# First three sequences: time mixing of k and v folded into scaled weights on TensorE

### What does this kernel compute?

```python
xx = jnp.pad(x, ((0, 0), (1, 0), (0, 0)))[:, :-1, :]      # x of the token before
xk = x * time_mix_k + xx * (1.0 - time_mix_k)
xv = x * time_mix_v + xx * (1.0 - time_mix_v)
xr = x * time_mix_r + xx * (1.0 - time_mix_r)
k = jnp.einsum('btc,dc->btd', xk, Wk)
v = jnp.einsum('btc,dc->btd', xv, Wv)
r = jnp.einsum('btc,dc->btd', xr, Wr)
w = -jnp.exp(time_decay)
rwkv = jax.nn.sigmoid(r) * wkv(w, time_first, k, v)       # wkv: a scan over the tokens
return jnp.einsum('btc,dc->btd', rwkv, Wo)
```

### Which lines change?

For sequences 0, 1 and 2, k and v are computed as (mix scaled into the weights) times x plus (keep scaled into the weights) times the shifted x, four matmul calls for each half of the output instead of two. ScalarE scales the weights once, eight activations of 128x256, after the front copy of sequence 0; the scaled weights lie in the tiles `yo` and `xh`, which are first used for their own purpose later, and one wait guards that. For these sequences the scalings of shifted x (`fade`) and the mixes of k and v are gone; r is mixed as before, and sequences 3 to 15 as before. One semaphore for all mixes becomes two.

```diff
-        faded = [sig("faded_" + m, 2) for m in "kvr"]
-        mixed = sig("mixed", 6)
+        FOLDED = 3
+        faded = [sig("faded_k", 2, FOLDED), sig("faded_v", 2, FOLDED), sig("faded_r", 2)]
+        mixed_kv = sig("mixed_kv", 4, FOLDED)
+        mixed_r = sig("mixed_r", 2)
+        folded_w = sig("folded_w", 8)
...
+        folded = (yo, xh)
...
+            def folded_product(dst, weight, m, done):
+
+                for h in range(H):
+                    for part in range(2):
+                        mm = nc.tensor.matmul(dst, weight[:, 2 * part + h, m * P:(m + 1) * P],
+                                              xt1[:, h, 1 - part:1 - part + T],
+                                              start=h == 0 and part == 0, stop=h == H - 1 and part == 1)
+                mm.then_inc(done.sem, 1)
...
+                def project_kv(m, half, src):
+                    if is_folded(a):
+                        te.wait_ge(xt1_ready.sem, xt1_ready.at(a))
+                        te.wait_ge(folded_w.sem, 4 * m + 4)
+                        folded_product(pk[:, half, :], folded[m], half, kvr_done)
+                    else:
+                        te.wait_ge(mixed_kv.sem, mixed_kv.at(a, 2 * m + 2))
+                        product(pk[:, half, :], wa[:, m], half, src, kvr_done)
...
-                        product(pk[:, half, :], wa[:, 0], half, xk, kvr_done)
+                        project_kv(0, half, xk)
...
-                        product(pk[:, half, :], wa[:, 1], half, xv, kvr_done)
+                        project_kv(1, half, xv)
...
                         if on(a):
-                            act.wait_ge(mixed.sem, mixed.at(a))
+                            act.wait_ge(mixed_r.sem, mixed_r.at(a))
+                            if is_folded(a):
+                                act.wait_ge(kvr_done.sem, kvr_done.at(a, 2 * H))
+                            else:
+                                act.wait_ge(mixed_kv.sem, mixed_kv.at(a))
                         act.copy(xt1[:, h, 1:1 + T], pt[:, h, :]).then_inc(xt1_ready.sem, 1)
...
                     copy_front()
-                    fade(0, 0)
-                    fade(0, 1)
+                    if is_first(n):
+                        act.wait_ge(attn_w_in.sem, 16)
+                        for m in range(2):
+                            for part, by in ((0, vec[:, 2 + m]), (1, keep[:, m])):
+                                for h in range(H):
+                                    act.activation(folded[m][:, 2 * part + h, :], wa[:, m, h, :], ACT.Identity,
+                                                   scale=by[:, h:h + 1]).then_inc(folded_w.sem, 1)
                     if on(b):
                         copy_proj()
                         first_tap()
-                    for m in (1, 2):
-                        for h in range(H):
-                            fade(m, h)
+                    for m in range(3):
+                        if m == 2 or not is_folded(n):
+                            for h in range(H):
+                                fade(m, h)
...
-                    mix(n, 0, xk)
                     if on(b):
                         convolve(b)
-                    mix(n, 1, xv)
...
+                    if is_first(g):
+
+                        dve.wait_ge(kvr_done.sem, kvr_done.at(FOLDED - 1, 2 * H))
                     v.tensor_tensor(xh[:], x2t[:], hh[:], ALU.add).then_inc(xh_ready.sem, 1)
```

More of the change, by code:

```diff
@@ L32, with __init__ @@
 class Signal:
-    def __init__(self, sem, per):
-        self.sem, self.per = sem, per
+    def __init__(self, sem, per, begin=0):
+        self.sem, self.per, self.begin = sem, per, begin
     def at(self, seq, n=None):
-        return self.per * seq + (self.per if n is None else n)
+        return self.per * seq + ((self.per if n is None else n) - self.per * self.begin)
     def rises(self, seq, n):
@@ L65, in ps, with sig @@
             return ctx.enter_context(nc.psum_tensor(name, shape, F32))
-        def sig(name, per):
-            return Signal(ctx.enter_context(nc.semaphore(name)), per)
+        def sig(name, per, begin=0):
+            return Signal(ctx.enter_context(nc.semaphore(name)), per, begin)
         vec = sb("vec", [P, NV, H])
@@ L275, in build, with is_folded @@
         front, back = slice(0, HT), slice(HT, T)
+        def is_folded(seq):
+            return isinstance(seq, int) and seq < FOLDED
+        folded = (yo, xh)
         def is_first(seq):
@@ L609, in body @@
                 if on(a):
-                    te.wait_ge(mixed.sem, mixed.at(a, 2))
                     for half in range(H):
@@ L624, in body @@
                 if on(a):
-                    te.wait_ge(mixed.sem, mixed.at(a, 4))
                     for half in range(H):
                         te.wait_ge(k_ready.sem, k_ready.at(a, half + 1))
-                        product(pk[:, half, :], wa[:, 1], half, xv, kvr_done)
+                        project_kv(1, half, xv)
                 if on(g):
@@ L637, in body @@
                 if on(a):
-                    te.wait_ge(mixed.sem, mixed.at(a))
+                    te.wait_ge(mixed_r.sem, mixed_r.at(a))
                     for half in range(H):
@@ L1147, in mix @@
                         v.scalar_tensor_tensor(out=dst[:, h, :], in0=xt1[:, h, 1:1 + T], scalar=vec[:, 2 + m, h:h + 1],
-                                               in1=dst[:, h, :], op0=ALU.mult, op1=ALU.add).then_inc(mixed.sem, 1)
+                                               in1=dst[:, h, :], op0=ALU.mult, op1=ALU.add).then_inc((mixed_r if m == 2 else mixed_kv).sem, 1)
                 def last_sum(halves=range(2)):
```

### What does the profiler show before the change?

The page is one execution under the profiler, slowest core; times in us unless marked ns, Lnnn a source line. Parts: engine busy times, 40 slices in busy tenths (PEclk is TensorE's granted clock), DMA queues, the critical chain, the costliest instruction groups (busy, mean ns, idle before and its releaser), DMA issues. The chain is left out here.

```text
span 955.0 us, 15810 instructions
## 1 busy us (share of the span) xinstructions
PE 875.7 (92%) x4292; PEld 481.6 (50%) x4292; DVE 854.5 (89%) x1581; ACT 722.0 (76%) x1237; POOL 224.2 (23%) x472
## 2 busy tenths in 40 slices
PE   3557999999999999999999999999999999979896
PEld 1233555555545555554555555555555555445543
DVE  6897999999999999999999999999999999967563
ACT  4748697887878788787878788687978878565554
POOL 3470413131141403113140322214131221111100
PEclk9778999999999999999999999999999999999999
DMA  7110100101020100102010020101001010100000
GB/s 215 45 44 1 45 1 5 63 1 67 0 66 0 36 30 0 66 0 66 0 53 13 0 66 0 66 0 66 0 0 66 1 45 1 45 0 23 1 23 22
DMA packets 28788, 29.66 MB, mean 31 GB/s; under 512 B 2106, under 2 KB 28500, under 8 KB 28500
## 3 DMA queue, kind: packets, MB, share of 16 engines
q1 hardware_dynamic: 28756, 29.27, 9.3%
HBM read 20.87 MB, written 8.39 MB: 31 GB/s over the span
## 5 line engine op out<-in xcount | busy, mean ns | idle before, releaser
L1385 DVE SCALAR_TENSOR_TENSOR comb<-ye,rw,comb 128x256 f32<-128x256 f32 x448 | 216.2, 483 | 19.6 <-ACT ye L767 5.4
L767 ACT ACTIVATE ye<-pe 128x512 f32<-128x512 f32 x256 | 151.2, 596 | 106.4 <-PE pe L465 94.5
L465 PE MATMUL pe<-weh,x1l 128*128 128x512 f16 x512 | 194.0, 379 | 0.0
L464 PE MATMUL pe<-wel,x1h 128*128 128x512 f16 x512 | 194.0, 379 | 0.0
L463 PE MATMUL pe<-weh,x1h 128*128 128x512 f16 x512 | 194.0, 379 | 0.0
L461 PE MATMUL pe<-brow,ones 128*128 128x512 f16 x256 | 97.1, 379 | 18.1 <-ACT ye L767 18.1
L416 POOL TENSOR_TENSOR msv<-ms,rms_eps_c 128x2 f32<-128x2 f32 x32 | 10.9, 342 | 408.5 <-ACT sq L787 408.5
L387 POOL TENSOR_TENSOR mo<-st 128x4 f32<-128x4 f32 x32 | 21.7, 678 | 297.5 <-DVE st L1167 193.8
L465 PEld LDWEIGHTS pe<-weh,x1l 128*128 128x128 f16 x512 | 50.0, 98 | 60.5
L464 PEld LDWEIGHTS pe<-wel,x1h 128*128 128x128 f16 x512 | 50.0, 98 | 60.5
L463 PEld LDWEIGHTS pe<-weh,x1h 128*128 128x128 f16 x512 | 50.1, 98 | 50.4
(11 more groups left out here) (168 smaller groups left out, 1947.4 us busy)
## 6 DMA issues: line engine op xcount, KB each, us to landing
xa<-in_x SPq DMA_DIRECT2D x16, 512.0 KB, 3.6
xres<-in_x SPq DMA_DIRECT2D x16, 512.0 KB, 4.4
out_y<-yo SPq DMA_DIRECT2D x15, 512.0 KB, 2.9
ye<-in_w_expert SPq DMA_DIRECT2D x2, 1024.0 KB, 8.2
wa<-in_w_attn SPq DMA_DIRECT2D x1, 1024.0 KB, 11.7
out_y<-yo SPq DMA_DIRECT2D x2, 256.0 KB, 2.1
wpw<-in_w_pw SPq DMA_DIRECT2D x1, 256.0 KB, 11.7
wout<-in_w_out SPq DMA_DIRECT2D x1, 256.0 KB, 6.9
```

Source lines behind the costliest of these rows:

```text
L464: nc.tensor.matmul(dst, x1h[:, h, tok], wel[:, h, cols], start=False, stop=False)
L465: mm = nc.tensor.matmul(dst, x1l[:, h, tok], weh[:, h, cols], start=False, stop=h == H - 1)
L767: act.activation(ye[:, i % NY, :], pe[:, i % 2, :], ACT.Silu, scale=1.0 / WSCALE).then_inc(ye_ready.sem, 1)
L1385: v.scalar_tensor_tensor(out=comb[:, t, :], in0=src, scalar=rw[:, t, e:e + 1], in1=comb[:, t, :], op0=ALU.mult, op1=ALU.add).then_inc(comb ...
```

### What were the times without the change?

| what | value |
| --- | --- |
| device time, median of 3 | 960.25 us (957.25 to 960.66) |
| profiled execution: time, span | 956.83 us, 955.0 us |
| TensorE busy | 875.7 us (92%) |
| VectorE busy | 854.5 us (89%) |
| ScalarE busy | 722.0 us (76%) |
| GpSimd busy | 224.2 us (23%) |
| in 0:100 of the span: TensorE, VectorE, ScalarE busy | 57.9, 81.0, 65.1 us |
| granted TensorE clock in 30:40, 40:50, 60:70, 70:80 | 0.73, 0.59, 0.59, 0.55 |
| first expert matmul of sequence 0 begins at | 98.98 us |

### Faster or slower?

Slower: a run takes 1.1% more time than it did.

The kernel after the change took 971.31 us (median of 4, 968.73 to 973.82) against 960.45 us before (957.25 to 962.27): 10.9 us more, a ratio of 1.011 with an interval of 1.0079 to 1.014. It is slower by 1.1%, clear of noise though under 2%, and just above the range of the prediction, which ended at 971.0 us.

The account below looks back on a forecast made before the run. It took a chain through all engines, none of them full, to bound the pipeline's fill. The sequences' terms came to 9 us, less 2.5 us for the clock: +6.5 us, so 966.5 us, range 960.0 to 971.0 us.

Parts of the forecast that it names:

- What bounds the fill: Before the first expert matmul at 98.98 us, a chain through all engines sets the pace; its delay delays the end about equally.
- Sequence 0 and the earlier k of sequence 1: 7 us more on v, partly absorbed by ScalarE's idle 3.31 us; sequence 1's input some 3 us later, 2.9 us given back.
- Sequence 1: 7 us more ahead of the output projection, whose first half VectorE reached late; 4.5 us remain.
- Sequence 2: 7 us more for k and v, less the 2.40 us that r waited for its mix: 4.6 us.
- The clock: A busier TensorE should run less at the low clock in the fill, as in k's matmuls; 2.5 us taken back.
- The rival forecast of about 956 us: Full clock through three k products, 2.8 us each, and faster GpSimd statistics leave k's earlier start a gain; faster 0.08.

### Why was the prediction wrong in size and right in direction?

**The main cause.** The loss comes from the doubled matmuls of k and v of the first three sequences, which lie on the chain that fills the pipeline. With the start of both kernels made alike, by holding VectorE's work on the expert weights until GpSimd had finished its first statistics, the change cost 9.3 us (968.63 against 959.36 us). With k and v at half their matmuls and all else of the change kept, the kernel took 954.38 us, 14.3 us less; with the matmuls doubled in the kernel before and nothing else changed it took 975.0 us, 15.6 us more. The rest of the change, above all the missing mixes and scalings of data, gains 5.0 us, and 14.3 - 5.0 is the 9.3 us. About 1 us of the 5.0 is probably due to the wait that makes the starts alike: it puts the first k of the kernel before 1.0 us later (18.41 instead of 17.43 us) and cannot do so after the change, where k needs no mix.

**What bounds the fill: right.** The forecast said that a chain through all engines sets the time of the fill, and that the delay of the first expert matmul becomes the delay of the end. In the pair with like starts that matmul came 9.0 us later and the end of the span 8.7 us later (966.8 against 958.1 us).

**Sequence 0 and the earlier k of sequence 1: right in sum.** The forecast had 7 us more ahead of the copy of sequence 1's transposed input, of which ScalarE's idle 3.31 us absorb a part, so that the input comes some 3 us late, and k of sequence 1 on time. The copy ended 2.5 us late, and k began at 43.70 us against 43.91 us: without a mix to wait for it follows the copy at once. Two things inside it were not forecast and partly cancel: k of sequence 0 began 1.8 us earlier (16.63 against 18.41 us), where the forecast had the weight scalings fill the gap, and it ran 0.8 us longer than its doubling at full speed.

**Sequence 1: mis-sized by 1 us.** The forecast let VectorE absorb 2.5 us, since it came to the output projection that much after its first half. The projection began 6.7 us late, and k of sequence 2 was 5.45 us late where 4.5 us were forecast. VectorE adds the projection in two halves, and after the change it waited for both, 3.29 us and then 1.04 us; slack measured against the first half was not slack against the second.

**Sequence 2: forecast 4.6 us, measured 3.55 us** (9.0 - 5.45). The 2.40 us that r had waited for its mix were absorbed as forecast. A new wait of 1.42 us came in, since ScalarE makes the tanh of r only after the exponentials that stand behind the later copy of v; k, with less of its time at the low clock, and a wait of 0.74 us that closed gave back more than that. That the two terms together came out right is luck in part: the second was forecast 1 us too small and this one 1 us too large.

**The clock: this step failed.** The terms before it came to 9 us, near the 9.3 us measured; then the forecast took back 2.5 us, because a busier TensorE should spend less time at the low clock. It gave back 0.5 us. With like starts k's matmuls of the three sequences held TensorE for 5.50, 6.40 and 5.71 us before, where 3.44 us are full speed (v's pace), and for 9.74, 9.86 and 7.82 us after, where 6.87 us are. The excess is 2.1, 3.0 and 2.3 us before and 2.9, 3.0 and 0.9 us after: 7.3 against 6.8 us. The granted clock shows what this is for sequence 1 (two stretches, of the kernel before and of the kernel after; the third number from the end is the clock, as a share of 2.4 GHz):

```profile
44.00:50.00 6.00, 6.00 (x8) 2.52 (x9) 2.88 (x4) 4.63 (x6) 0.00 (x0) 0.52 0.00 0
44.00:54.00 10.00, 10.00 (x18) 4.11 (x18) 9.27 (x12) 5.00 (x7) 1.57 (x5) 0.72 0.13 42
```

The first is near the lower level of 1.2 GHz; the second is a mean over a stretch that runs at 0.50 until 48 us and at 1.00 from 50 us. In front of k TensorE stays idle while statistics and normalising run, and the clock falls there: it was 0.50 in 38:44 before and in 40:44 after, and k of sequence 1 began at the low level in both. It did so although its gap had become shorter, since TensorE was idle for 7.45 us ahead of sequence 1's transposes and for 3.55 us behind them before, and for 4.03 and 0.87 us after. The Trainium skill, "TensorE: Matmul & The Clock Gate", section "What's actually happening", says that "the default state is throttled, and activity releases the throttle". By that rule work added behind an idle gap in which the clock has fallen starts throttled all the same, and the trace agrees with that for sequence 1. The forecast had counted the matmuls that are added and not looked at the gap ahead of them.

The other two sequences are less clear. For sequence 2 the gap is as long as before (10.92 us against 10.62 us ahead of the transposes that precede k) and the clock is at 0.50 on its far side in both, yet the excess fell by 1.4 us; why is open. For sequence 0 the matmuls run at the same slow pace at first (weight loads 0.85 us apart, as in sequence 1 at a clock of 0.50), but the granted clock reads 1.00 in 18:24 before and in 16:26 after. So for sequence 0 the low clock is inferred from the pace and not shown.

**The rest of the difference, and a range that was too narrow for it.** The measured 10.9 us are 1.6 us over the 9.3 us of the pair with like starts. No run says what they are; two things can make them up. One is the 1 us by which the pair probably understates the change. The other is the start. In the profiled execution after the change, GpSimd's small statistics of sequence 0 met VectorE's work on the expert weights and ended 5.4 us late; in that before only the last of them was lengthened, to 1.09 us from 0.20. The code up to there is the same in both kernels. With that work held back until the statistics were done, 10 runs of the kernel before spread over 4.7 us, where 23 without it spread over 9.6. A median of four runs can therefore carry a part of that spread; what else moves these runs is open. I did not look at the spread of the start when I set the upper end at 971.0 us.

**The rival forecast of about 956 us did not come.** It needed the full clock under all three k products, 2.8 us for each, and GpSimd faster. The clock did not come: the excess was 6.8 us, against 7.3 us before. GpSimd was faster in one place, where it did not help: its statistics of sequence 1 were done at 27.06 us instead of 36.23 us, but ScalarE, held by the late v, took them only at 38.75 us. Where ScalarE does wait for it, ahead of the second norm of sequence 0, the wait was 7.63 us before and 7.93 us after.

**Why halving k or v is worth the same, and both not twice as much.** With v alone at half its matmuls the kernel took 958.04 us, with k alone 957.99 us, with both 954.38 us. Work on a chain costs its full length only while no other engine is the later one. The first 10.3 us that are taken out return 10.6 us; of the next 10.3 us only 3.6 return. With both halved ScalarE waits for GpSimd again (3.32 us; not at all with one halved), r of sequence 2 waits for its mix (2.46 us; 2.22 us with v alone halved, not at all with k alone), and VectorE no longer waits for the output projection but is late for it. That these account for the difference is argued from the rows and not shown by a run of its own.

### What carries over to other kernels?

In the fill of a pipeline no engine is full, yet each one's work can be on the chain; moving work from two lightly loaded engines to a third pays only if the chain gets shorter, so price the new work where it stands in the order, and the old work by the wait it caused and not by its busy time. Here 20.6 us of TensorE at full speed bought 5.0 us of shorter waits, or about 4 us. Take slack between two engines from the last piece that is waited for. Credit a higher clock only where the rows show that TensorE keeps it across an idle gap like the one that will be left: here it was at 0.50 behind the one of 4.03 us as behind the one of 7.45 us.

### What did the runs show of the hardware?

A GpSimd operation on 128x4 numbers that takes 0.20 us alone took 2.27 us when a VectorE operation of 2.29 us had started just ahead of it. In the two traces that differ in this, GpSimd's statistics began 0.56 us later (6.85 instead of 6.29 us) and VectorE's work on the weights 0.39 us sooner (8.55 instead of 8.94 us), and the input of the first sequence came 5.4 us later.

With TensorE idle for 4.03 us ahead of the transposes of sequence 1, the granted clock fell from 1.00 to 0.50 in that gap, as it did with 7.45 us before the change.
